# A fused ResNeXt and Swin block: second MLP layer with fixed weights, V by head parity, split first MLP layer

### What is the reference?

```python
    x = _L0_conv_ref(x, ...)          # relu(conv block + x)
...
        y = _ln(x, norm1_w, norm1_b)
        y = jnp.roll(y, (-SS[0], -SS[1]), axis=(1, 2))
        ...
        attn = jnp.einsum('bhnd,bhmd->bhnm', q, k) * scale
        attn = attn + bias[None]      # and the shift mask
        attn = jax.nn.softmax(attn.reshape(B * nW, h, N, N), axis=-1)
        out = jnp.einsum('bhnm,bhmd->bhnd', attn, v)...
        out = out @ proj_w.T + proj_b
        x = shortcut + out
        z = _ln(x, norm2_w, norm2_b)
        z = jax.nn.gelu(z @ fc1_w.T + fc1_b, approximate=False) @ fc2_w.T + fc2_b
        return x + z
```

### What was edited?

- The second MLP layer keeps a 128x128 block of fc2 as the stationary operand and streams the 392 tokens of a strip; the output comes out with channels on partitions. ScalarE copies it to SBUF (yt) and four transposes bring it back to tokens. The layer is now issued in two halves.
- V is computed for each window once, for even heads into PSUM partitions 0 to 48 and for odd heads into partitions 64 to 112 (the columns of the V weights are reordered by head parity on the host, and all windows share one PSUM bank). VectorE copies out the even heads and ScalarE the odd ones, in place of a masked multiply on VectorE over doubled rows. The scores' rows in sc are padded from 49 to 64 so that the transposed probabilities have the same layout (113 rows in place of 98).
- fc1 (with the norm's weight folded in) and z are each split in an fp32r high part and an fp32r low part; a hidden block is three fp32r matmuls (high x high, low x high, high x low) in place of one f32 matmul.
- The norms are applied as (x + negm) * rstd by scalar_tensor_tensor, rstd given as a broadcast tensor, in place of a tensor_scalar with scale and shift; one step of the factors on GpSimd goes away.

```diff
             def values(t, j):
 
-                wait(pe, b_out[j], b_before(t, j, 0))
-                for w in range(4):
-                    rows = xt[:, 4 * j + w].rearrange("c v n -> c (v n)")
-                    mm = nc.tensor.matmul(RB[j][0:PT, C * w:C * w + C], rows, wqkv[:, 2 * C:3 * C],
-                                          start=True, stop=True)
-                mm.then_inc(b_full[j], 1)
+                if j == 0:
+                    wait(pe, b_out[0], 5 * t.n - 3)
+                for w in range(4 * j, 4 * j + 4):
+                    for hh in range(2):
+                        mm = nc.tensor.matmul(RB[0][QROWS * hh:QROWS * hh + N, 64 * w:64 * w + 64], xt[:, w],
+                                              wqkv[:, 2 * C + 64 * hh:2 * C + 64 * hh + 64], start=True, stop=True)
+                if j == 1:
+                    mm.then_inc(b_full[0], 1)
 
             def project(t, i):
...
+                        mm = nc.tensor.matmul(score_bank(q)[QROWS * v:QROWS * v + QROWS, p],
                                               qt[32 * q:32 * q + 32, w],
-                                              km[32 * q:32 * q + 32, w].rearrange("p h m -> p (h m)"),
+                                              km[32 * q:32 * q + 32, w],
                                               start=True, stop=True)
...
                 for q in range(QUADS):
-                    mm = nc.tensor.transpose(RB[j % 2][0:PT, 128 * q:128 * q + 128],
-                                             sc[:, t.u, q, j].rearrange("p h m -> p (h m)"), ident[:])
+                    mm = nc.tensor.transpose(RB[j % 2][0:VT, 128 * q:128 * q + 128],
+                                             sc[:, t.u, q, j].rearrange("p h m -> p (h m)")[:, 0:VT], ident[:])
                 mm.then_inc(b_full[j % 2], 1)
...
-
-            def mlp_out(t, p):
+                cols = slice(128 * j, 128 * j + 128)
+                nc.tensor.matmul(ring[:, 0:ST], fc1_hi[:, cols], zt_hi[:], start=True, stop=False)
+                nc.tensor.matmul(ring[:, 0:ST], fc1_lo[:, cols], zt_hi[:], start=False, stop=False)
+                nc.tensor.matmul(ring[:, 0:ST], fc1_hi[:, cols], zt_lo[:], start=False, stop=True).then_inc(full, 1)
+
+            def mlp_out(t, r):
 
                 pe.wait_ge(c_out, C_JOBS * t.n + 3)
-                pe.wait_ge(hidden_out, 2 * t.n + 2)
-                for c in range(HC):
-                    mm = nc.tensor.matmul(RC[0:PT, C * p:C * p + C], g[:, c, PT * p:PT * p + PT], fc2[:, c, :],
-                                          start=c == 0, stop=c == HC - 1)
-                if p == PAIRS - 1:
+                pe.wait_ge(hidden_out, 2 * t.n + r + 1)
+                for c in (2 * r, 2 * r + 1):
+                    mm = nc.tensor.matmul(RC[:, 0:ST], fc2[:, c, :], g[:, c], start=c == 0, stop=c == HC - 1)
+                if r == 1:
                     mm.then_inc(c_full, 1)
+
+            def mlp_to_tokens(t):
+                pe.wait_ge(c_out, C_JOBS * t.n + 4)
+                for p in range(PAIRS):
+                    mm = nc.tensor.transpose(RC[0:PT, C * p:C * p + C], yt[:, PT * p:PT * p + PT], ident[:])
+                mm.then_inc(c_full, 1)
...
+                if t3.there():
+                    mlp_out(t3, 0)
                 if t1.there():
                     row_sums(t1)
                     attend(t1, 0)
                 if t3.there():
-                    mlp_out(t3, 0)
                     mlp_out(t3, 1)
                 if t1.there():
                     attend(t1, 1)
...
                 if t3.there():
-                    mlp_out(t3, 2)
-                    mlp_out(t3, 3)
+                    mlp_to_tokens(t3)
                 if t1.there():
...
                 act.wait_ge(a_full, A_JOBS * t.n + 1)
-                xhat = RA[:, 0:ST].rearrange("c (w n) -> c w n", n=N).unsqueeze(2).to_broadcast([C, WINS, 2, N])
-                nc.scalar.activation(xt[:], xhat, ACT.Identity, scale=ln[:, 0:1], bias=ln[:, 1:2]).then_inc(a_out, 1)
+                nc.scalar.activation(xt[:].rearrange("c w n -> c (w n)"), RA[:, 0:ST], ACT.Identity, scale=ln[:, 0:1],
+                                     bias=ln[:, 1:2]).then_inc(a_out, 1)
...
+            def v_out(t):
+                act.wait_ge(b_full[0], 4 * t.n - 2 if t.c or not t.fixed else 1)
+                act.wait_ge(vb_clear, 1)
+                nc.scalar.activation(vb[QROWS:VT, t.u, :, :, 1], RB[0][QROWS:VT, :].rearrange(
+                    "p (w q d) -> p w q d", w=WINS, q=QUADS), ACT.Copy).then_inc(b_out[0], 1)
...
-                nc.scalar.activation(zt[:], RC[:, 0:ST], ACT.Identity, scale=ln[:, 2:3],
-                                     bias=ln[:, 3:4]).then_inc(c_out, 1)
+                nc.scalar.activation(zt_hi[:], RC[:, 0:ST], ACT.Copy).then_inc(c_out, 1)
...
+            def yt_out(t):
+                act.wait_ge(c_full, C_JOBS * t.n + 4)
+                nc.scalar.activation(yt[:], RC[:, 0:ST], ACT.Copy).then_inc(c_out, 1)
...
+                    step("fc1b", V.tensor_tensor, out=fc1b[:], in0=bank[2][:, 0:HC], in1=fc1b[:], op=ALU.add)
+                    step("fc1_scaled", V.tensor_scalar, fc1[:], fc1[:], ln[:, 2:3], None, ALU.mult)
+                    step("fc1_hi", V.tensor_copy, fc1_hi[:], fc1[:])
+                    step("fc1_lo", V.tensor_tensor, out=fc1_lo[:], in0=fc1[:], in1=fc1_hi[:].bitcast(fp32),
+                         op=ALU.subtract)
...
-            def v_out(t, j):
-                dve.wait_ge(b_full[j], b_before(t, j, 0) + 1 if t.c or not t.fixed else 1)
-
-                V.tensor_tensor(out=vb[:, t.u, 4 * j:4 * j + 4],
-                                in0=RB[j][0:PT, :].rearrange("p (w h d) -> p w h d", w=4, h=HEADS),
-                                in1=vmask[:].unsqueeze(1).to_broadcast([PT, 4, HEADS, D]),
-                                op=ALU.mult).then_inc(b_out[j], 1)
+            def v_out(t):
+                dve.wait_ge(b_full[0], 4 * t.n - 2 if t.c or not t.fixed else 1)
+
+                V.tensor_copy(vb[0:N, t.u, :, :, 0], RB[0][0:N, :].rearrange(
+                    "p (w q d) -> p w q d", w=WINS, q=QUADS)).then_inc(b_out[0], 1)
+
+            def zt_rest(t):
+                dve.wait_ge(c_out, C_JOBS * t.n + 1)
+                V.tensor_tensor(out=zt_lo[:], in0=RC[:, 0:ST], in1=zt_hi[:].bitcast(fp32),
...
-                    V.tensor_tensor(out=sc[:, t.u, q].rearrange("p k h m -> p (k h m)"), in0=bank[q][:, 0:ST],
-                                    in1=b.rearrange("p k h m -> p (k h m)"), op=ALU.add).then_inc(s_out, 1)
+                    V.tensor_tensor(out=sc[:, t.u, q, :, :, 0:N], in0=score_bank(q), in1=b,
+                                    op=ALU.add).then_inc(s_out, 1)
...
-                    ins = V.tensor_scalar(dst[:, p, :], src[:, p, :], lnp[:, 8, i, p:p + 1], lnp[:, 9, i, p:p + 1],
-                                          ALU.mult, ALU.add)
+                    ins = V.scalar_tensor_tensor(dst[:, p, :], src[:, p, :], lnp[:, 7, i, p:p + 1],
+                                                 lnp[:, 8, i, p:p + 1].to_broadcast([PT, C]), ALU.add, ALU.mult)
...
-                P.tensor_scalar(dev_eps, dev, 1.0 / C, LN_EPS, ALU.mult, ALU.add)
-                tt(negm, sum_, half_, ALU.mult).then_inc(small, 1)
+                P.tensor_scalar(dev_eps, dev, 1.0 / C, LN_EPS, ALU.mult, ALU.add).then_inc(small, 1)
...
+                tt(negm, sum_, half_, ALU.mult)
                 tt(rstd, var, half_, ALU.pow).then_inc(small, 1)
-                pool.wait_ge(small, before + 5)
-                tt(shift, negm, rstd, ALU.mult).then_inc(small, 1)
```

More of the change, by code:

```diff
@@ L18 @@
 PT = 2 * N
+VT = 64 + N
 ST = WINS * N
@@ L68, in shape_constants @@
     c["headmask"] = np.stack([(ch // D % 2 == hh) * np.float32(D ** -0.5) for hh in range(2)], 1).astype(np.float32)
-    row = np.arange(PT) // N
-    c["vmask"] = np.broadcast_to((row[:, None, None] == (np.arange(HEADS) % 2)[None, :, None]),
-                                 (PT, HEADS, D)).astype(np.float32).reshape(PT, HEADS * D)
+    row = np.arange(VT)
+    c["vmask"] = np.broadcast_to(((row // QROWS)[:, None, None] == np.arange(2)[None, :, None]) &
+                                 ((row % QROWS)[:, None, None] < N), (VT, 2, D)).astype(np.float32).reshape(VT, 2 * D)
     i, o = np.arange(2 * MID)[:, None] % HALF, np.arange(HALF)[None, :]
@@ L138 @@
 BIAS_PREP = ["abs", "exp", "ln", "positive", "softplus", "denominator", "sigmoid", "recip", "product", "magnitude",
-             "sign", "scaled", "exponent", "power", "signed", "tab", "hidden_ps", "hidden", "table_ps", "table"]
+             "sign", "scaled", "exponent", "power", "signed", "tab", "hidden_ps", "hidden", "table_ps", "table",
+             "fc1b_ps", "fc1b", "fc1_scaled", "fc1_hi", "fc1_lo"]
 PREP = CONV_PREP + BIAS_PREP
@@ L182, in program @@
         fc1 = sb("fc1_sb", [C, HID])
+        fc1_hi, fc1_lo = [sb(f"fc1_{i}", [C, HID], fp32r) for i in ("hi", "lo")]
         fc2 = sb("fc2_sb", [128, HC, C])
```

(70 more changed lines are left out.)

48 lines of the change are left out of this document (23 added, 25 removed).

### What does the profiler show before the change?

One profiled execution on the slowest core, in us unless ns is written; L12 is line 12 of the kernel. 1 busy time (PEld: TensorE's weight loads), 2 busy tenths in 40 slices (PEclk: granted clock), 3 DMA queues, 4 the chain that ended last, 5 costly groups with the idle time before them and its releaser, 6 DMA issues.

```text
span 5295.3 us, 197343 instructions
## 1 busy us (share of the span) xinstructions
PE 4843.6 (91%) x73224; PEld 3669.2 (69%) x73224; DVE 3643.9 (69%) x7453; ACT 3405.9 (64%) x5387; POOL 2623.6 (50%) x3763
## 2 busy tenths in 40 slices
PE   3688888599999999999999999999999999999998
PEld 1455566477777777777777777777777777777776
DVE  2233333577777777777777777777777777777775
ACT  1233333377777777777777777777777777777776
POOL 6233333355555555555555555555555555555554
PEclk7899999799999999999999999999999999999999
DMA  2344443100000000000000000000000000000000
GB/s 63 103 130 129 133 130 117 34 26 25 26 26 26 26 26 26 26 25 25 26 26 25 25 26 26 26 26 25 25 25 26 26 26 26 26 26 26 26 25 22
DMA packets 304837, 219.26 MB, mean 41 GB/s; under 512 B 49206, under 2 KB 252008, under 8 KB 304680
## 3 DMA queue, kind: packets, MB, share of 16 engines
q1 hardware_dynamic: 304680, 216.83, 14.0%
HBM read 111.15 MB, written 111.94 MB: 42 GB/s over the span
## 4 chain that ended last, share of the span: by engine, by line
PE 70%; DVE 15%; issue 8%; ACT 3%; SPq 2%; DVEq 1%; POOL 1%; DMA 0%; ACTq 0%; POOLq 0%
PE bank L659 13%; PE bank L651 11%; PE bank L575 9%; DVE xn L1012 8%; PE bank L582 7%; PE bank L592 5%; PE bank L517 5%; PE bank L638 4%; PE bank L567 4%; DVE sc L987 4%; PE bank L530 4%; ACT shared L823 2%; PE bank L605 2%; PE bank L628 2%; PE bank L617 2%
## 5 line engine op out<-in xcount | busy, mean ns | idle before, releaser
L659 PE MATMUL bank<-fc_sb,g 128*98 128x128 f32 x8192 | 998.6, 275 | 1.5 <-ACT g L817 1.5
L659 PEld LDWEIGHTS bank<-fc_sb,g 128*98 128x98 f32 x8192 | 910.2, 165 | 19.8 <-ACT g L817 2.7
L651 PE MATMUL bank<-zt,fc_sb 128*128 128x392 f32 x2048 | 895.0, 519 | 3.0 <-ACT zt L810 2.3
L1153 POOL TENSOR_TENSOR res<-x,projb 98x512 f32<-98x512 f32 x256 | 325.4, 1271 | 1122.2 <-DVE x L1029 1122.2
L1012 DVE TENSOR_SCALAR xn<-x,lnp 98x128 f32<-98x128 f32 x1024 | 838.1, 879 | 4.0 <-POOL lnp L1082 4.0
L1171 POOL TENSOR_TENSOR sc<-sc,mx 128x784 f32<-128x784 f32 x512 | 775.5, 1517 | 11.2 <-DVE mx L993 3.3
L987 DVE TENSOR_TENSOR sc<-bank,shared 128x392 f32<-128x392 f32 x1024 | 528.8, 558 | 324.5 <-PE bank L592 324.4
L817 ACT ACTIVATE g<-bank,fc1b 128x392 f32<-128x392 f32 x1024 | 586.7, 587 | 247.8 <-PE bank L651 244.5
L605 PEld LDWEIGHTS bank<-ident_sb,sc 128*98 128x98 f32 x4096 | 465.2, 127 | 174.7 <-issue 98.1
L1082 POOL TENSOR_TENSOR lnp<-st 98x8 f32<-98x8 f32 x777 | 144.9, 214 | 847.9 <-DVE st L875 847.9
L971 DVE TENSOR_TENSOR shared<-bank,vmask_sb 98x512 f32<-98x512 f32 x512 | 354.0, 691 | 283.0 <-PE bank L575 283.0
(11 more groups left out here) (87 smaller groups left out, 7698.9 us busy)
## 6 DMA issues: line engine op xcount, KB each, us to landing
x<-x_scratch SPq DMA_DIRECT2D x768, 49.0 KB
out_x<-y SPq DMA_DIRECT2D x672, 49.0 KB
xc_even<-in_x SPq DMA_DIRECT2D x128, 196.0 KB
shared<-in_x SPq DMA_DIRECT2D x128, 196.0 KB
x_scratch<-xc_even SPq DMA_DIRECT2D x128, 196.0 KB
x_scratch<-shared SPq DMA_DIRECT2D x128, 196.0 KB
x<-x_scratch SPq DMA_DIRECT2D x256, 38.5 KB
out_x<-y SPq DMA_DIRECT2D x224, 38.5 KB
```

The costliest lines, as they stand in the source:

```text
L651: nc.tensor.matmul(ring[:, 0:ST], fc1[:, 128 * j:128 * j + 128], zt[:], start=True, stop=True).then_inc(full, 1)
L659: mm = nc.tensor.matmul(RC[0:PT, C * p:C * p + C], g[:, c, PT * p:PT * p + PT], fc2[:, c, :], start=c == 0, stop=c == HC - 1)
```

### How fast was the old version?

| | before |
|---|---|
| time, median of 3 runs | 5295.98 us (5291.1 to 5300.63) |
| profiled execution, own time | 5297.13 us |
| its span | 5295.3 us |
| PE busy (matmuls) | 4843.6 us, 91% |
| PEld busy (weight loads, overlap PE) | 3669.2 us, 69% |
| DVE busy | 3643.9 us, 69% |
| ACT busy | 3405.9 us, 64% |
| POOL busy | 2623.6 us, 50% |
| chain that ended last | PE 70%, DVE 15%, issue 8%, ACT 3% |
| mean granted TensorE clock | 0.98 of 2.4 GHz |

### What happened to the run time?

Change in run time: -3.8%.

The changed kernel takes 5092.85 us (median of 4 runs, 5085.75 to 5096.85) against 5294.73 us beside it: ratio 0.9617, 95% interval 0.9602 to 0.9631, so 3.8% faster. The forecast was 4860 us. The gain has the forecast sign, and less than half its size: 202 us instead of 435. The time lies just inside the range of 4640 to 5100 us.

What follows compares the result with a forecast made beforehand. The prediction took TensorE's work to bound the kernel: 1.8 us saved a strip, less 0.1 us for new waits, gives 1.7 x 256 = 435 us, so 4860 us, range 4640 to 5100.

Steps and rivals of the forecast that it cites:

- That TensorE sets the pace, and removed work is saved time until another chain closes: Steady stretch: TensorE's matmuls, busy 817.69 of 850 us, set the pace; TensorE time removed is time saved until another chain closes.
- VectorE stays off the path: VectorE, busy 663.69 of 850 us, would lose 2.2 us of work a strip and not set the pace.
- 0.1 us a strip net for waits: New waits from ScalarE's added copies, z's low part and the late gelu would cost 0.1 us net a strip.
- Second MLP layer, forecast 0.40 us a strip: On TensorE, 32 instructions taking 3.48 us become four blocks and four transposes taking 3.08 us, saving 0.40 us a strip.
- V by head parity, forecast 0.75 us: V's matmuls on TensorE, two times 0.88 us, would take 1.0 us because two column tiles can overlap, saving 0.75 us.
- First MLP layer in fp32r, forecast 0.66 us: Four f32 matmuls, 2.64 us, become twelve fp32r ones at an assumed 0.165 us, 1.98 us, saving 0.66 us a strip.
- The norms, forecast to take 2.2 us of work off VectorE: If the two-input form brings x's norm from 877 to 334 ns a tile, VectorE loses 2.2 us a strip.
- The sum: The TensorE savings of the second MLP layer, V and the first MLP layer together: 1.8 us a strip.

### Why was the prediction right in direction and wrong in size?

**The main cause of the measured outcome.** The kernel is faster because TensorE, which set the pace before, has 0.93 us less work in a strip, and because the second MLP layer's first half now fills a wait. It is no faster than that because a loop over VectorE now sets the pace: a strip takes 15.85 us (16.66 before), and TensorE with its own waits alone would take 15.55, as it did when GpSimd's subtraction was cut short and VectorE's loop with it. The second MLP layer is the largest part: with it back in its old form and place the changed kernel took 5260 us instead of 5093, 167 of the 202 us. With only its first half moved behind the row sums again it took 5178 us, so 85 us of those are the place: before, TensorE waited there for ScalarE to copy the transposed probabilities, 0.59 us a strip by the waits view (0.75 by the mean start times of its steps), and that wait is absent afterwards.

**That TensorE sets the pace, and removed work is saved time until another chain closes: right, and the other chain did close.** The forecast held that VectorE stays off the path; it did not. The forecast took 0.1 us a strip net for waits, and net they grew by 0.11 us. That agreement is a cancellation it did not see: 0.75 us of waiting at the row sums and 0.10 us for xn went, 0.66 us for the gelu and 0.30 us for ot (VectorE's product of attention output and reciprocal row sums, which the projection reads) came. The two new ones belong to two loops, TensorE's of 15.55 us and VectorE's of 15.85 on average. In one strip of the changed kernel VectorE's runs from the end of the scores at 3009.92 us over bias, maxima, xn, z and ot to the projection at 3019.15 us (9.23 us), and from a projection at 3003.18 us to the end of the next scores (6.74 us): 15.97 us, the whole of that strip; the strip after it took 15.74. With ScalarE's copy of V moved behind the gelu, TensorE's wait for gelu vanished, and the kernel took 5087 us, unchanged. With GpSimd's subtraction cut so that VectorE's loop was short it took 5007 us, and with both 4884 us, TensorE busy all the time. So 209 us were to be had only by shortening both loops. A larger saving on TensorE behind the scores would have met VectorE's loop. One between the projection and the scores, where V and the first two hidden blocks stand, shortens both: with the first MLP layer back in f32 a strip grew by 0.25 us, just as much as those two blocks.

**Second MLP layer, forecast 0.40 us a strip: mechanism right, size too small for what it brought.** Its steps fell from 3.669 to 3.366 us with the transposes back, 0.30 us. What the forecast left out is its place in the order, worth 85 of the layer's 167 us (0.33 us a strip). The trace of before shows the wait at the row sums; no term of the sum stood for it.

**V by head parity, forecast 0.75 us: the term that failed most.** V's own matmuls took 1.17 us, not the estimated 1.0. But where a 128x128 matmul follows V's small tiles its weight load starts with it and not ahead of it, and the steps on both sides of V are longer: K, between its halves, went from 0.676 to 0.855 us, and Q with the z transposes ahead of it from 1.013 to 1.092. So V gives 0.32 us on TensorE. The kernel before showed this cost already: its hidden block between the two halves of the scores, which are small tiles too, took 0.856 us, and its last block 0.661. V also puts a 0.59 us copy on ScalarE ahead of a 1.28 us table load and gelu 0. With both MLP layers and the norms back, and V alone changed, the kernel took 5319 us against 5295, ratio 1.0048 (1.0031 to 1.0064): alone, V is a loss of 0.5%. What V is worth beside the other parts was not measured.

**First MLP layer in fp32r, forecast 0.66 us: the price of one matmul was nearly right, the saving half.** One matmul of 392 columns takes 0.176 us; 0.165 was assumed, with no row behind it. But a block of three took 0.62 to 0.73 us, not 0.50, as the first of a block costs 0.26 to 0.29 us, and with the scores' small tiles behind it the last one costs 0.27. The old price was off too: four times 0.66 is 2.64 us, and the four blocks took 3.03 before. They fell from 3.03 to 2.73 us, 0.31 us. Beside V's new tiles the f32 block behind V takes 0.10 us more than before, so a part of the shortfall counted here is V's. Back in f32 the changed kernel took 5146 us: the split is worth 53 us.

**The norms, forecast to take 2.2 us of work off VectorE: wrong.** x's norm went from 877 to 912 ns a tile on average, while z's, the same instruction and shape, takes 340. The condition of that sentence, that the two-input form would bring x's norm to 334 ns, did not hold. Two of its four tiles are slow, because of what runs beside them: 1.61 us beside GpSimd's subtraction and 1.36 us beside its bias sum, against 0.34 for the other two. With the subtraction cut from 1.54 to 0.37 us the first of these fell to 0.44 us and the other stayed at 1.37, so the mean fell to 621 ns. Back as scale and shift, the changed kernel took 5053 us; the new form costs 40 us. The Trainium skill, "SBUF — State Buffer", section "Who interferes with whom", says that a VectorE instruction with two inputs in SBUF contends with a GpSimd one that reads SBUF. By that rule a two-input norm doesn't escape GpSimd, and the traces agree: 1.61 us for the tile beside GpSimd's full subtraction, 0.44 us beside the cut one. The form with two scalars didn't escape it either, at 1.55 us beside the subtraction.

The sum: forecast 1.8 us a strip less TensorE work, measured 0.93 us. Of the 0.88 us between them V is 0.43, the first MLP layer 0.35 and the second 0.10. These sizes, not the net of the waits, are the step of the sum that failed, V's above all. Beside it failed the condition that VectorE would lose work and stay off the path. The net of the waits came out as forecast by luck.

### What carries over to other kernels?

Price a rearranged matmul together with its neighbours in the order: a step of small tiles lengthened the steps beside it by 0.08 to 0.18 us here, and together they took back nearly half of the 0.57 us that V's own matmuls saved. A wait that ends at one engine may be the slack of a second loop; before counting it as a gain, follow the loop through every engine to the same step of the next strip. And a job that can be split is worth placing where TensorE waits, which here brought as much as its cheaper form (85 of 167 us).

### What did the runs show of the hardware?

One fp32r matmul of 128x128 weights and 392 columns followed the next at 0.176 us at full clock, where one f32 matmul took 0.66 us. Three of them took 0.62 to 0.73 us from start to start, and one f32 matmul in the same four places 0.66 to 0.86.

After V's 128x64 tiles the weight load of a 128x128 matmul started with the matmul and not 0.10 us ahead of it, and the f32 matmul of 392 columns, with a step in V's form behind it too, took 0.855 instead of 0.660 us to its successor.

VectorE's pass over 98x128 f32 elements took 340 ns where GpSimd ran nothing beside it, 1608 ns beside GpSimd's 1.56 us subtraction and 1358 ns beside its 1.32 us bias sum, in a form with two tensor inputs; 335, 1547 and 1311 ns beside the same jobs in the form with two scalars. The pass lasts about as long as the GpSimd job that it meets.
